# Scaling turned rows in place in PSUM, a share factor made graph by graph, and separate signals for the first x and the columns

### Which function is being tuned?

```python
# encoder
nx = _ln(x, ln1_g, ln1_b)
q, k, v = nx @ wq + bq, nx @ wk + bk, nx @ wv + bv      # 8 heads of 32
bias = where(adj > 0, 0.1 * adj * adj, -inf)
out = softmax(q @ k.T / sqrt(32) + bias) @ v
x1 = x + (out @ wo + bo)
n2 = _ln(x1, ln2_g, ln2_b)
x = x1 + gelu(n2 @ w1 + b1) @ w2 + b2
# two attention layers, k = 0 and 1
q, kk = x @ Wq[k].T + bq[k], x @ Wk[k].T + bk[k]
attn = where(mask, 0, softmax(where(mask, -1e10, q @ kk.T / sqrt(128))))
x = layer_norm(x + (attn @ x) @ Wc[k].T, ln_g[k], ln_b[k])
# a third one
w = softmax(where(adj == 0, -inf, (x @ Wq) @ (x @ Wk).T / sqrt(256)))
x = layer_norm(x + (w @ (x @ Wv)) @ Wo + bo, gamma, beta)
# a layer with a mean per label of adj, a gated update of x, and a norm
```

### Which lines change?

Three things are changed.

- The scaled rows stay in the PSUM bank that holds the turned ones. ScalarE writes over its own source, and VectorE makes both parts from the bank. This goes for nx of groups 2 and 3, for n2 of all four groups, and for the second attention layer of all four; the first layer's path already read the bank, and the third layer still writes the SBUF tile. The parts of n2 get a pair of tiles of their own, where the low one shared memory with the full one.
- The share factor of the first two attention layers (0 where the row is fully masked, else 1/total) is made by one `tensor_scalar` for each of the two graphs, where one `scalar_tensor_tensor` made both.
- x of group 0 and the columns have a semaphore each; they shared one. VectorE's first statistics wait for x alone, and ScalarE's first scaling and the gate biases for the columns.

```diff
-            n2T_hi, (n2T_full, n2T_lo) = sb("n2T_hi", [P, C, TOK], F32R, encoder), in_place("n2T_lo", [P, C, TOK], encoder)
-            n2T_parts = n2T_hi, n2T_lo
+            n2T_parts = pair("n2T", [P, C, TOK], encoder)
...
+        def nx_full(g):
+            return nxT_of(g)[0][:, :, :] if g.group in WHOLE else halves(front(g)[0][:, :])
...
             def load_cols(g):
-                load(cols[:, :], cols_dram, landed["first_x_landed"])
+                load(cols[:, :], cols_dram, landed["cols_landed"])
...
             def gate_biases(g):
-                pool.wait_ge(landed["first_x_landed"], 32)
+                pool.wait_ge(landed["cols_landed"], 16)
...
             def nxT(g):
                 act.wait_ge(ev["nxT_psum"], g.now)
                 if g.group == 0:
-                    act.wait_ge(landed["first_x_landed"], 32)
+                    act.wait_ge(landed["cols_landed"], 16)
...
-                scaled_columns(nxT_of(g)[0], front(g)[0], ev["nxT_full"], "ln1_g", "ln1_b")
+                scaled_columns(nx_full(g), front(g)[0], ev["nxT_full"], "ln1_g", "ln1_b")
...
-                scaled_columns(n2T_full, bank[6], ev["n2T_full"], "ln2_g", "ln2_b")
+                scaled_columns(halves(bank[6][:, :]), bank[6], ev["n2T_full"], "ln2_g", "ln2_b")
...
-                        scaled_columns(a.xT_full, bank[a.base], a["xT_out"], f"norm_g{n - 1}", f"norm_b{n - 1}")
+                        scaled_columns(a.xT_full if n == 2 else halves(bank[a.base][:, :]), bank[a.base], a["xT_out"], f"norm_g{n - 1}", f"norm_b{n - 1}")
...
             def nx_split(g):
                 dve.wait_ge(ev["nxT_full"], g.now)
-                full, parts = nxT_of(g)
-                split(full[:, :, :], whole(parts), ev["nxT_lo"])
+                split(nx_full(g), whole(nxT_of(g)[1]), ev["nxT_lo"])
...
-                split(n2T_full[:, :, :], whole(n2T_parts), ev["n2T_lo"])
+                split(halves(bank[6][:, :]), whole(n2T_parts), ev["n2T_lo"])
...
-                        split(a.xT_full[:, :, :], whole(a.xT), a["xT_lo"])
+                        split(a.xT_full[:, :, :] if n == 2 else halves(bank[a.base][:, :]), whole(a.xT), a["xT_lo"])
...
-                dve.wait_ge(landed[("first_x_landed", "second_x_landed", "x_landed", "x_landed")[g.group]], 32 if g.group == 0 else 16)
+                dve.wait_ge(landed[("first_x_landed", "second_x_landed", "x_landed", "x_landed")[g.group]], 16)
...
-                    dve.scalar_tensor_tensor(out=share, in0=shift, scalar=-score_scale[n] * MASKED / 2, in1=inv, op0=ALU.is_lt, op1=ALU.mult).then_inc(dve_step, 1)
+                    for b in range(PAIR):
+                        last = dve.tensor_scalar(share[:, b:b + 1], shift[:, b:b + 1], -score_scale[n] * MASKED / 2, inv[:, b:b + 1], ALU.is_lt, ALU.mult)
+                    last.then_inc(dve_step, 1)
```

More of the change, by code:

```diff
@@ L355, in __getitem__ @@
                 return self.ev[event]
-        landed = sems("first_x_landed second_x_landed x_landed first_adj_landed adj_landed first_rows_landed fused_psum w_hi w_hi_pool w_lo w_lo_pool setup_done")
+        landed = sems("first_x_landed cols_landed second_x_landed x_landed first_adj_landed adj_landed first_rows_landed fused_psum w_hi w_hi_pool w_lo w_lo_pool setup_done")
         w_landed = {first: nc.alloc_semaphore(name=f"w{first}_landed") for first in sorted(set(LANDING.values()))}
```

### What did one profiled run look like?

One profiled execution on the slowest core, in us unless ns is written; L12 is line 12 of the kernel. 1 busy time (PEld: TensorE's weight loads), 2 busy tenths in 40 slices (PEclk: granted clock), 3 DMA queues, 4 the chain that ended last, 5 costly groups with the idle time before them and its releaser, 6 DMA issues.

```text
span 254.3 us, 5319 instructions; the slowest of 8 cores (253.4 to 254.3 us)
## 1 busy us (share of the span) xinstructions
PE 238.0 (94%) x1968; PEld 221.6 (87%) x1968; DVE 196.8 (77%) x559; ACT 153.2 (60%) x407; POOL 130.7 (51%) x160
## 2 busy tenths in 40 slices
PE   7898978899999999999999999999999999999971
PEld 7787767699999989999999999789899998799970
DVE  1168797999998687996798767978877756797585
ACT  2258988793586797759955568473462356434420
POOL 2234637459522254690462999878855460025511
PEclk9999999999999999999999999999999999999996
DMA  5889930000050000200000700000000000000211
GB/s 128 216 259 231 325 151 0 3 0 4 0 169 0 3 0 4 82 4 0 0 3 1 250 0 0 4 0 0 3 0 0 3 0 3 0 3 3 82 41 41
DMA packets 6889, 12.81 MB, mean 50 GB/s; under 512 B 592, under 2 KB 4688, under 8 KB 6736
## 3 DMA queue, kind: packets, MB, share of 16 engines
q1 hardware_dynamic: 6864, 12.48, 16.1%
HBM read 11.43 MB, written 1.05 MB: 49 GB/s over the span
## 4 chain that ended last, share of the span: by engine, by line
PE 63%; ACT 15%; DVE 10%; POOL 8%; issue 3%; DVEq 0%; POOLq 0%; ACTq 0%
PE bank L1179 14%; PE bank L1181 13%; PE bank L1180 13%; PE bank L1173 10%; ACT prob L666 6%; PE bank L1516 4%; PE bank L1168 3%; PE bank L1286 2%; POOL X L547 2%; POOL X L549 2%; DVE hid_lo L833 1%; POOL maskT L582 1%; POOL rstd L514 1%; ACT xT_full L627 1%; ACT L688 1%
## 5 line engine op out<-in xcount | busy, mean ns | idle before, releaser
L510 POOL TENSOR_SCALAR var<-mv 128x2 f32<-128x2 f32 x16 | 3.8, 236 | 53.5 <-DVE mv L821 47.3
L538 POOL TENSOR_TENSOR prob<-prob,share_e 128x1024 f32<-128x1024 f32 x8 | 17.0, 2129 | 22.0 <-DVE share_e L933 22.0
L666 ACT ACTIVATE prob<-prob,shift_e 128x128 f32<-128x128 f32 x64 | 24.8, 393 | 0.4 <-DVE shift_e L924 0.3
L688 ACT ACTIVATE hid_lo_full<-bank,cols 128x256 f32<-128x256 f32 x32 | 13.4, 470 | 12.9 <-PE bank L1181 12.8
L735 ACT ACTIVATE X<-X,offset,rstd 128x256 f32<-128x256 f32 x28 | 15.3, 595 | 8.9 <-POOL offset L518 8.9
L817 DVE BATCH_NORM_STATS2 stats<-X 128x6 f32<-128x256 f32 x44 | 16.5, 418 | 5.0 <-DMA cols<-in_cols 4.4
L1179 PE MATMUL bank<-xT_hi,w_lo 128*128 128x256 f32 x64 | 18.8, 294 | 0.1
L1179 PE MATMUL bank<-n2T_hi,w_lo 128*128 128x256 f32 x64 | 18.7, 292 | 0.2
L1179 PE MATMUL bank<-w_hi,hid_lo 128*128 128x256 f32 x64 | 18.5, 290 | 0.0
L1181 PE MATMUL bank<-w_hi,hid_hi 128*128 128x256 f32 x64 | 18.0, 282 | 0.0
L1180 PE MATMUL bank<-w_lo,hid_hi 128*128 128x256 f32 x64 | 18.0, 281 | 0.0
(11 more groups left out here) (182 smaller groups left out, 925.9 us busy)
## 6 DMA issues: line engine op xcount, KB each, us to landing
w_lo_full<-in_w SPq DMA_DIRECT2D x11, 512.0 KB, 5.8
first_raw<-in_w SPq DMA_DIRECT2D x2, 512.0 KB, 5.5
w_hi_full<-in_w SPq DMA_DIRECT2D x2, 512.0 KB, 5.9
rows<-in_rows SPq DMA_DIRECT2D x1, 1024.0 KB, 6.0
out_rows<-X SPq DMA_DIRECT2D x3, 256.0 KB, 2.2
X<-in_x SPq DMA_DIRECT2D x2, 256.0 KB, 4.5
X<-in_x SPq DMA_DIRECT2D x1, 512.0 KB, 4.9
adj_in<-in_adjT SPq DMA_DIRECT2D x1, 512.0 KB, 4.3
```

What stands on the lines that cost most here:

```text
L538: pool.tensor_tensor(p_, p_, share.unsqueeze(2).broadcast_to([P, HEADS, P]), ALU.mult).then_inc(ev["prob"], 1)
L666: last = act.activation(p_, p_, ACT.Exp, bias=shift[:, h:h + 1], scale=-1.0, accum_out=total[:, h:h + 1])
L688: last = act.activation(hid_of(g, p)[0][:, j, :], bank[6][:, j * TOK:(j + 1) * TOK], ACT.Gelu, bias=col("b1", 2 * p + j))
```

### How long did it take before?

| what | value |
|---|---|
| time, median of 3 runs | 256.1 us (255.88 to 256.1) |
| the profiled execution's own time | 256.13 us |
| its span | 254.3 us (cores: 253.4 to 254.3) |
| TensorE busy | 238.0 us, 94% |
| VectorE busy | 196.8 us, 77% |
| ScalarE busy | 153.2 us, 60% |
| GpSimd busy | 130.7 us, 51% |
| granted TensorE clock, slowest core | 0.992 |

### What did the forecast say?

TensorE was taken to bound nearly the whole kernel, with a gap of 3.7 us only between 30 and 60 us. The sum was 256.1 - 0.25, or 255.8 us, other terms 0; range 255.0 to 256.6 us, 8 times in 10.

### Faster or slower?

About level: a run takes 0.23% more time than it did.

The changed kernel takes 256.63 us (median of 13 runs, 256.18 to 257.06), the kernel before 256.1 us in the same comparison (13 runs). The ratio is 1.0023, 95% interval 1.0016 to 1.0030: about 0.6 us slower, a small loss and a real one. The profiled execution took 256.80 us; its cores span 253.3 to 255.0 us, where they spanned 253.4 to 254.3 before. In a few executions, whatever the kernel, some cores get a clearly lower clock and take some per cent longer; ratios and average spans leave these runs out.

A forecast was written before the change was run, and what follows sets the result against it.

The forecast's parts named there:

- 0.165 us less for each split: VectorE's splits from PSUM: cast rises from 544 to about 685 ns, subtraction falls from 984 to about 678 ns.
- About 1.6 us of VectorE goes: Ten changed splits, each 0.165 us shorter, take about 1.6 us off VectorE's work.
- TensorE would get about half: Between 30 and 60 us, three splits save VectorE 0.5 us together; TensorE gains about half, 0.25 us.
- The other seven fall where TensorE never waits and give nothing: The seven changed splits outside 30 to 60 us give TensorE nothing.
- An earlier x, the shifted load and the share factor count nothing: Kernel start and attention: warming matmuls hold TensorE until 8.32 us, first adjacency has slack, share factor becomes two operations; 0 each.
- ScalarE unchanged: ScalarE still scales 128x256 twice, only into PSUM; counted as unchanged.
- The way to the other side: Strongest way to slower: longer casts, some 0.15 us more per split on VectorE's full stage, slower ScalarE writes; 256.7 us.

The follow-up runs named there:

- the encoder's six: Kernel before with only nx of groups 2 and 3 and n2 of all four groups split from PSUM: 257.02 us against 256.21, ratio 1.0026.

### Why was the prediction wrong?

The forecast was 255.8 us, 0.25 us faster, with a range of 255.0 to 256.6 us; 256.63 us was measured, 0.6 us slower by the ratio. The main cause: where GpSimd does not stretch it, VectorE's cast of 128x512 takes 0.26 us longer out of a PSUM bank than from SBUF (681 to 692 ns against about 420), and at four places TensorE stands ready for what lies behind that cast. Together they cost TensorE 0.24 + 0.21 + 0.15 + 0.24 = 0.84 us, and one cast that GpSimd had stretched to 1.21 us takes 0.66 us out of the bank and gives 0.34 us of it back for good. Another 0.1 us came back between 70 and 104 us by a way that was not traced. That leaves TensorE 0.4 us late. With the in-place scaling alone the kernel was 0.21% slower, with the rest of the change alone 0.05% faster (interval from 0.17% faster to 0.07% slower, so no difference that the time shows).

- **"0.165 us less for each split": wrong, the step that failed.** This step set the longer cast (544 to 685 ns) against the shorter subtraction (984 to 678 ns). It took 544 and 984 ns, means over splits of which most were short and a few very long, as the price of each. One by one, the three splits between 30 and 60 us took 420 and 692 ns, so that the bank made them 0.26 us longer and not 0.165 us shorter. The stretch sat elsewhere: of the ten subtractions in the group whose mean is 984 ns, seven took 0.69 us and three about 1.66 us, and two of these three belong to the third attention layer, which the change leaves in SBUF. Those ten are not the ten that change, either: four are of the third layer, and the four of n2 stood in a row of their own, with a subtraction of 692 ns. With the right sizes the same sum would have been 3 x 0.26 = 0.8 us more on VectorE in that stage, and by the prediction's own half 0.4 us more on TensorE.
- **"About 1.6 us of VectorE goes": wrong.** The ten splits take 13.8 us before and after. Seven times 0.26 us longer is paid by three that were stretched and no longer are.
- **"TensorE would get about half" of the stage's difference: the place and about the share were right, the sign was not.** TensorE lost 0.45 of VectorE's 0.78 us there. Of the three splits, two lie ahead of something that TensorE awaits: nx of group 2 costs it 0.24 us (through the copy of the probabilities that stands behind it in VectorE's order) and n2 of group 0 costs 0.21 us.
- **"The other seven fall where TensorE never waits and give nothing": wrong.** Between 60 and 90 us TensorE is busy 29.96 of 30 us, but a full busy share says only that it had not waited yet; and between 90 and 118 us it was busy 27.42 of 28 us, another gap that the prediction passed over. n2 of group 1 (near 69 us) costs 0.15 us, the second layer's split of group 3 (near 167 us) 0.24 us, and the second layer's split of group 0 (near 105 us) gives 0.34 us. With only the seven splits read from PSUM that had run at 420 and 692 ns, TensorE ended 0.85 us late; with only the encoder's six, 0.69 us late, and that kernel was 0.26% slower.
- **An earlier x, the shifted load and the share factor count nothing: right within 0.15 us.** The signals and the share factor alone gave 256.10 us against 256.21. The cores' spans were 0.15 us shorter on average, which may be a small gain of this part. The first adjacency was issued at 3.70 instead of 2.18 us, and TensorE was nowhere over 0.08 us off; the share factor takes 2.7 us of VectorE in all, with one instruction of 334 ns or two of 209 ns.
- **ScalarE unchanged: nearly.** It takes 527 ns into a bank and 559 took into SBUF, 0.06 us for each pair, too little to pay for the cast.
- **The way to the other side was the true one.** The prediction named it (the cast loses its short form of SBUF and ScalarE may be slower too) at 0.15 us a split and 256.7 us, and gave slower a chance of 0.19. Its mechanism was right in VectorE's half, its size too small per split, and ScalarE's writes got shorter where it had them longer. That its 256.7 us lies so near 256.63 is in part luck: 0.15 instead of 0.26 us for each split and no cast that gives time back made up for each other. Two other rows of the kernel before, by line and shape, could have decided it: a cast of another tile took 423 ns from SBUF and n2's subtraction 692 ns; the list of each split's duration would have shown the three stretched ones as well.

The Trainium skill, "VectorE: DVE Perf Modes", section "Why PSUM operands drop a tier", says that fp32 from PSUM falls to the single rate, as the double one needs both SBUF read ports and PSUM has one. The trace agrees in direction: 512 columns took 420 ns from SBUF and 681 to 692 ns from a bank, 1.6 times as long. The Trainium skill, "SBUF — State Buffer", section "Who interferes with whom", says that a cast at the double rate and GpSimd take turns on a shared port pair, and that an operation with two SBUF inputs contends with a GpSimd instruction that reads SBUF. The traces agree, with 1.21 us for a cast started 0.36 us into a GpSimd operation of 1.28 us, and 1.51 us for a subtraction that an extra copy ahead of it had moved behind the start of GpSimd's casts.

What stays open: whether reading only the three stretched splits from PSUM makes the kernel faster. On the four cores with an undisturbed clock the spans of all runs were 0.30 us shorter (interval 0.17 to 0.43), but the time of the slowest core (ratio 0.9996, interval 0.9983 to 1.0010) did not show it. The time lost by the whole change, 0.6 us, is also 0.1 to 0.2 us more than the 0.41 us by which TensorE ended late on the median core of the profiled run. That rest was not traced, and it may be noise, as the interval of the ratio reaches from 0.4 to 0.8 us.

### What carries over to other kernels?

Before pricing an instruction by the mean of its group, look at each of its instances: a group can hold two kinds (free and stretched by another engine) and instructions that the change does not touch, they sit at fixed places in a kernel with a fixed order, and only those at the places that change count. In this kernel, moving a cast's source from SBUF to PSUM took away the stretch where GpSimd was at work (0.51 to 0.56 us of a cast) and cost 0.26 us for 512 fp32 columns at the seven other places, so it is to be decided split by split. And an engine that is busy all through a stretch may still be one quarter of a us from waiting; what the work on another engine is worth there is known only from how long its result lay ready.

### What did the runs show of the hardware that was not expected?

- An extra VectorE copy of 0.27 us cost TensorE 1.07 us, because it moved a subtraction with two SBUF inputs into a GpSimd operation (0.69 us became 1.51 us). The collisions come back alike on all eight cores (1509 to 1521 ns), so they are part of the schedule and not noise.
- ScalarE's scaling of 128x256 is faster with a bank as its target than with SBUF, 527 ns against 559. The Trainium skill, "ScalarE: Activation LUTs", section "Step-by-step: what each stage is for", says that PSUM is the nearer and faster target for ScalarE, and the trace agrees.
- The first product of TensorE starts between 8.8 and 10.0 us on the cores of one run of the kernel before, since the warming matmuls ahead of it follow each other at about 0.11 us on some cores where they still take 0.21 us on others. That is twice the effect studied here, so a comparison of traces has to be counted from behind it.
